# The context and x issued from ScalarE's DMA queue, the weights alone on SyncE's

### Which function is being tuned?

```python
q = layernorm(x) @ Wq            # 512 x 4096
k, v = ctx @ Wk, ctx @ Wv        # 512 x 1024 each
q, k = q * cos[pos] + rotate_half(q) * sin[pos], k * cos[pos] + rotate_half(k) * sin[pos]
k, v = repeat(k, 4), repeat(v, 4)
a = softmax(where(mask == 0, -1e9, q @ k.T / sqrt(128)))
x = x + (a @ v) @ Wo             # 4096 x 512
h = (layernorm(x) @ U1) @ V1 + b1
x = x + ((silu(h[..., :1376]) * h[..., 1376:]) @ U2) @ V2 + b2
```

### Which lines change?

The transfers of the context (`cfp`, with the positions in its last column) and of x leave SyncE's program and stand at the head of ScalarE's, ahead of its first table load. The order of the rest on SyncE is as it was.

```diff
@@ -69,7 +69,7 @@
 INNER, LAG = 3, 4
 
 UNSCALED = 3
-X_AT, MASK_AT = (0, 1), (3, 0)
+MASK_AT = 3, 0
 
 ROPES = [u for u in UNITS if u[0] in "qk"]
 NTH_ROPE = {u: n for n, u in enumerate(ROPES)}
@@ -239,14 +239,11 @@
 
         @block.sync
         def _(sp):
-            sp.dma_start(cfp[:], t["ctxT_pos"]).then_inc(c_in, 16)
             for n in range(BY_PIECES):
                 u, g = UNITS[n]
                 for c in range(0, CHUNKS, PIECE[n]):
                     if (n, c) == MASK_AT:
                         sp.dma_start(mask_raw[:], t["mask"]).then_inc(mask_in, 16)
-                    if (n, c) == X_AT:
-                        sp.dma_start(x[:], t["x"]).then_inc(x_in, 16)
                     piece = t["w" + u + "_pieces"][g, c // PIECE[n]]
                     sp.dma_start(raw[:, n, c:c + PIECE[n]], piece).then_inc(piece_in[n][c // PIECE[n]], 16)
             for n in range(BY_PIECES, len(UNITS)):
@@ -300,6 +297,10 @@
 
         @block.scalar
         def _(act):
+
+            act.dma_start(cfp[:], t["ctxT_pos"]).then_inc(c_in, 16)
+            act.dma_start(x[:], t["x"]).then_inc(x_in, 16)
+
             def copy(dst, src):
                 return nc.scalar.activation(dst, src, ACT.Copy)
```

### What does the profiler show before the change?

How to read it: one execution, slowest core, us unless ns; L and a number is a source line. 1 busy time by engine, 2 the same in 40 slices (tenths; PEclk the granted TensorE clock), 3 DMA queues, 4 the chain that set the end, 5 groups by cost and what they waited for, 6 DMA issues and landing times.

```text
span 104.0 us, 2015 instructions; the slowest of 8 cores (103.0 to 104.0 us)
## 1 busy us (share of the span) xinstructions
PE 98.2 (94%) x779; PEld 88.1 (85%) x779; DVE 68.7 (66%) x129; ACT 50.1 (48%) x128; POOL 8.9 (9%) x13
## 2 busy tenths in 40 slices
PE   5999599999999999999999999999999999899980
PEld 5999496499999999999898879988787789699950
DVE  0134036735474966698999999996999824678421
ACT  5006403233000578152995886935797480467510
POOL 4040003000000000000000000001600430003100
PEclk9999999999999999999999999999999999999999
DMA  1999999999999999999999999999981000000002
GB/s 29 214 292 280 321 342 342 345 337 347 340 334 343 315 362 328 372 334 343 343 296 362 321 347 362 304 327 292 305 252 43 0 0 0 0 6 0 0 0 101
DMA packets 5736, 24.92 MB, mean 240 GB/s; under 512 B 880, under 2 KB 1360, under 8 KB 3680
## 3 DMA queue, kind: packets, MB, share of 16 engines
q1 hardware_dynamic: 5552, 24.61, 72.6%
q10 hardware_dynamic: 144, 0.13, 0.4%
q0 software_dynamic: 32, 0.07, 0.2%
HBM read 24.54 MB, written 0.26 MB: 238 GB/s over the span
## 4 chain that ended last, share of the span: by engine, by line
PE 80%; DMA 9%; DVE 5%; SPq 2%; issue 1%; ACT 1%; DVEq 0%
PE QB L676 31%; DMA raw<-wq_pieces_d 9%; PE SB L736 8%; PE YB L699 7%; PE YB L703 6%; PE YB L700 6%; PE OB L764 4%; PE OB L877 2%; DVE t L444 2%; PE QB L703 2%; PE QB L699 2%; PE QB L700 2%; PE QB L892 2%; PE TP L746 2%; SPq L251 2%; PE SB L895 1%
## 5 line engine op out<-in xcount | busy, mean ns | idle before, releaser
L676 PE MATMUL QB<-xT,raw 128*128 128x128 f32 x256 | 30.2, 276 | 1.3 <-DMA raw<-wq_pieces_d 1.3
L676 PEld LDWEIGHTS QB<-xT,raw 128*128 128x128 f32 x256 | 29.3, 192 | 1.7 <-issue 1.4
L444 DVE TENSOR_TENSOR wl<-raw,wh 128x1024 fp32r<-128x1024 f32 x18 | 21.7, 1233 | 1.1 <-ACT wh L304 1.1
L304 ACT ACTIVATE wh<-raw 128x1024 fp32r<-128x1024 f32 x18 | 18.1, 1050 | 3.7 <-DMA raw<-wv_d 2.2
L358 ACT ACTIVATE probs<-sm,rmax 128x64 f32<-128x64 f32 x32 | 10.7, 335 | 4.5 <-DVE rmax L533 4.5
L699 PE MATMUL YB<-wh,oh 128*128 128x512 f32 x28 | 11.8, 423 | 0.0
L700 PE MATMUL YB<-wh,ol 128*128 128x512 f32 x28 | 11.1, 396 | 0.0
L444 DVE TENSOR_TENSOR t<-QB,cos 128x512 f32<-128x512 f32 x9 | 6.2, 687 | 5.8 <-PE QB L676 5.7
L304 ACT ACTIVATE oh<-OB 128x1024 fp32r<-128x1024 f32 (+1 forms) x5 | 4.2, 844 | 10.7 <-PE OB L764 10.7
L736 PEld LDWEIGHTS SB<-kT,qT 64*128 64x128 f32 x128 | 7.5, 187 | 1.9 <-DVE qT L444 0.9
L703 PE MATMUL YB<-wl,oh 128*128 128x512 f32 x28 | 8.8, 395 | 0.0
(11 more groups left out here) (123 smaller groups left out, 135.0 us busy)
## 6 DMA issues: line engine op xcount, KB each, us to landing
raw<-wo_d SPq DMA_DIRECT2D x8, 1024.0 KB, 16.6
raw<-wq_d SPq DMA_DIRECT2D x5, 1024.0 KB, 21.9
raw<-wq_pieces_d SPq DMA_DIRECT2D x6, 512.0 KB, 12.7
v<-v_d SPq DMA_DIRECT2D x1, 1376.0 KB, 19.9
raw<-wk_pieces_d SPq DMA_DIRECT2D x4, 256.0 KB, 5.9
raw<-wv_pieces_d SPq DMA_DIRECT2D x2, 512.0 KB, 11.5
raw<-wk_d SPq DMA_DIRECT2D x1, 1024.0 KB, 19.2
raw<-wv_d SPq DMA_DIRECT2D x1, 1024.0 KB, 20.1
```

Of the source, the lines that this page charges most:

```text
L304: return nc.scalar.activation(dst, src, ACT.Copy)
L444: return nc.vector.tensor_tensor(o, a, b, op)
L676: return nc.tensor.matmul(dst[:, n // 2, n % 2], raw[:, slot(u), c, n * P:(n + 1) * P], src[:, c, :], start=start, stop=c == CHUNKS - 1, s ...
```

### How long did it take before?

| | |
|---|---|
| median of 3 runs | 105.64 us (105.39 to 106.39) |
| the profiled execution, its time | 105.82 us |
| its span on the slowest core | 104.0 us (all cores 103.0 to 104.0) |
| busy, share of the span | PE 94%, DVE 66%, ACT 48%, POOL 9% |
| TensorE clock granted | 9 tenths or more in all 40 slices |
| SyncE's hardware queue | 24.61 MB, 72.6% of 16 engines' span |
| chain that ended last | PE 80%, DMA 9%, DVE 5%, SPq 2% |

### What was expected?

The prediction took the kernel, where the change acts, to be bound by the arrival of weights. Its sum was 105.64 - 0.5 = about 105.1 us, with the context's delay absorbed by slack; range 104.2 to 106.1 us.

### Did it help?

New time over old: 1.008, so slower.

The kernel with the change takes 1.008 times as long as the one before (95% interval 1.006 to 1.010). The medians of all runs, 22 of each kernel, are 106.80 us after and 105.75 us before. So the change costs about 0.85 us.

A forecast was written before the change was run, and what follows sets the result against it.

The forecast's parts named there:

- The first query piece would land 0.5 us earlier: At TensorE's 1.29 us wait before the first queries: issue 0.94 us earlier, half counted, so landing about 0.5 us earlier.
- a count of bytes that ended at 10.4 us: Weight stream up to 10.4 us: 2.1 MB moved, so it goes largely at the DMA engines' rate.
- The context would be late by 0.5 us: Before the rope transposes: context and gather some 0.5 us later, transposes could start at about 14.7 us, still leaving room.
- x was left out of the sum: Head of the kernel: x appears as an issue of about 0.45 us leaving SyncE at 1.63 us, without a landing term.
- The gain on one core: After the first query piece: TensorE runs almost without a gap, so the 0.5 us should reach the end nearly whole.
- The strongest way to the other side: Fair sharing between queues: context 1.5 us late, gather 2 us, rope transposes wait until about 16.2 us, kernel 106.6 us.

### Why was the prediction wrong?

The main cause of the slower time is that the two small transfers that are needed first lost their lead. With two queues issuing from the start, the weights run beside the context and x instead of behind them: VectorE read the context at 5.49 us (mean of the cores) instead of 3.91 us, and x at 7.80 instead of 6.85 us. The late context delays the gather of the rope rows, and the late x the normalised rows, and TensorE waited for the one or the other on seven of eight cores. On the unlucky cores they came later still (6.91 and 8.72 us), and the kernel ends with its slowest core: 105.0 against 104.0 us of span in the profiled executions, 1.008 (1.006 to 1.010) in time.

That the context is late by the sharing, and neither by ScalarE's queue nor by its place in the order, was isolated. With the weights held back until the context had landed, ScalarE's queue delivered the context at 3.59 to 4.08 us. With x alone moved to ScalarE's queue and the context left at the head of SyncE's, the context was read at 4.15 to 6.21 us and the kernel took 1.0077 of the time before. With everything on SyncE's queue in the order context, x, keys, it took 1.0009 (0.9984 to 1.0034). The Trainium skill's page "DMA: Bandwidth & Descriptors" says, in its section "Queues, rings and completion order", that each DMA engine takes turns between the queues that have work for it, a packet at a time; the landings agree. By equal turns (an estimate that takes the turns as equal in bytes) the context is complete when 0.53 MB have moved: between the 0.26 MB at which it was read before, at 3.91 us, and the 0.79 MB at which x was, at 6.85 us. Halfway is 5.4 us, and it was read at 5.49 us. x is then complete when its queue and the other have moved 0.53 MB each, 1.05 MB in all. In the kernel before, 1.05 MB is what stands up to and with the second key piece, and TensorE waited for that piece until 7.69 to 8.38 us on five cores; x was read at 6.95 to 8.72 us with the change.

The steps of the prediction, one by one:

- **The first query piece would land 0.5 us earlier, and TensorE's wait for it (1.29 us on the slowest core) would shrink by as much.** The wait shrank: after the change only one core of eight still waited there, 0.34 us. But that was mostly TensorE coming later itself, as on seven cores it had waited 0.43 to 0.93 us for the normalised rows of x. The piece was issued 0.69 to 0.94 us earlier and landed 0.2 us earlier in the mean: 0.7 to 1.3 us earlier on four cores, 0.3 to 0.9 us later on the other four. On the core that ended first the queries began at 11.06 us instead of 11.55 us and the span fell from 103.2 to 102.6 us. So the gain of 0.5 us exists on some cores only. The 0.5 us rested on a count of bytes that ended at 10.4 us, with 2.1 MB; until the piece landed, at 12.43 us, the same slices give about 2.8 MB, so transfers behind the piece had run beside it.
- **The context would be late by 0.5 us, which the slack before the rope transposes would take.** This step failed, in its size. The context was read 1.58 us later in the mean and up to 2.9 us later (at 6.91 instead of 4.03 us, on the core that became the slowest). The rope rows were copied at 15.77 us there, and the transposes waited 0.98 us for them. Even turns would have told it: the context is 0.26 MB, and with as much of the weights beside it the engines have to move 0.53 MB first.
- **x was left out of the sum, a term at nothing without a reason.** The prediction names only its issue slot. It is issued 0.46 us earlier and read 0.95 us later in the mean, since twice 0.53 MB now have to move where 0.79 MB stood up to and with it before. On the core that began the queries at 12.84 us TensorE got the normalised rows at 11.48 us, where it had them at 9.79 us before.
- **The gain on one core was taken for that of the kernel.** The page and the rows were those of one core. In the mean over 16 runs with the change and 23 before, the fastest core won 0.17 us (102.91 to 102.74 us), the mean core lost 0.34 us and the slowest 0.80 us (104.01 to 104.81 us). What doubles the spread of the cores costs time even where it helps some of them.
- **The strongest way to the other side** (a context late by 1.5 us, a gather late by 2 us, 106.6 us) was nearly what happened: 1.008 times 105.75 us is 106.6 us, the context was late by 1.58 us in the mean, and on the slowest core the transposes began at 16.25 us where it had them at about 16.2 us. But it has the loss by the gather alone, and x has a share. The upper end of the range, 106.1 us, didn't reach it.

How the 0.8% divides over the two ways is known only roughly. With the gather issued at a fixed 4.97 us on every core and in both kernels, the change still cost 0.5 us (1.0040 against 0.9992), most likely by x and the keys; the late issue of the gather has the rest, about 0.3 us, a difference that the intervals don't prove. The spans of all cores agree with such a share: with the held gather the mean core's loss of 0.34 us vanished, while the slowest core still lost 0.58 us (103.90 to 104.48 us). It is no clean cut: with the gather held, one of eight cores still waited 0.95 us for its rows. The two ways don't add up: moving the context alone (1.0067) or x alone (1.0077) already costs what both cost together, as either lets two queues run against each other. Why some cores fare so much worse than others, and not the same ones in each execution, was not found.

### What carries over to other kernels?

A single queue is also an order: here the context at its head was read at 3.6 to 4.3 us. A second queue that starts at the same moment takes that lead away (4.3 to 6.9 us) and saves only issue time: here the first query piece was issued 0.69 to 0.94 us earlier, and landed 0.2 us earlier in the mean. So in a stream that is bound by bandwidth keep on one queue, in the order of need, what heads a long chain. The Trainium skill's section "Issuing engines are not separate DMA queues", on the page "DMA: Bandwidth & Descriptors", says that several issuing engines save only the sequencer's time; here they saved it, and the kernel lost 0.8%. Count the bytes that have to move before each small transfer is complete, with as many bytes of the other queue, and compare all cores, since the slowest sets the time.

### What did the runs show of the hardware?

- A transfer at the head of its own queue is delayed by one that another queue starts at the same moment: the context, first in SyncE's queue and issued at 0.73 us, was read at 3.58 to 4.32 us without and at 4.15 to 6.21 us with x on ScalarE's queue.
- Two queues spread the cores: the distance from the fastest to the slowest core was 1.10 us with one queue (102.91 to 104.01 us) and 2.07 us with two (102.74 to 104.81 us).
- A gather of one and the same row of the table on all partitions and all cores, started at 2.57 us, took 2.3% of the DMA engines' span instead of 0.2%, went with a stream of 111 GB/s in one slice (280 before) and cost the kernel before 3.8%, a part of it by a granted clock of 0.54 after a long wait; a gather of 64 distinct rows at 4.97 us cost nothing (0.9992). The row and the moment were not told apart.
- TensorE's granted clock fell where the head of the kernel was held back: after TensorE was busy 0.67 of 2 us (12 to 14 us) it was 0.50 from 14 to 16 us, and 24 multiplications took 4.54 us instead of 2.92 us. On another core of that execution, busy for 0.49 of the same 2 us, the clock stayed at 1.00 and they took 2.92 us; what decides between the two was not found.
